# Output projection of row tiles 0 and 1 moved among the heads of the attention's second half, with attended units queued behind the scores

### Which function is being tuned?

```python
x = x + layernorm(attention(layernorm(x)) )          # latent attention, 16 heads
x = x + layernorm(ffn(layernorm(x)))

# attention, per batch (S=2048, D=2048, 16 heads, ranks and head parts of 64)
q   = rms_norm(h @ wq_a) @ wq_b;     ckv = h @ wkv_a
kv  = rms_norm(ckv[..., :64]) @ wkv_b          # k_nope and values of each head
q, k = concat(nope, rope(pe))
out = softmax(q @ k.T * 128**-0.5) @ values
return out.reshape(b, s, 1024) @ wo

# ffn: base matrix, plus the gated sum of the top 2 of 8 rank-16 updates
base   = x @ W.T + b
logits = x @ gate_w.T + gate_b
gates, idx = softmax(top_k(logits, 2))
return base + sum(gates * (x @ lora_A[idx].T) @ lora_B[idx].T)
```

### Which lines change?

The value product of each pair of passes is placed at every odd pass from pass 3, instead of at each pass from 15 to 27 and at 29 and 31. In passes 18 to 30 the output projection of row tiles 0 and 1 is put in as eight pieces of 512 columns, each of eight matmuls, into the PSUM bank of the other pass; VectorE copies each piece to SBUF and takes its statistics. GpSimd does the scaling and residual add of tile 0, and the second norm and transpose of tile 0 are also put before the end of the passes. ScalarE computes the two scale factors of tile 0 between exponentials. The attended units and side jobs become a generator; behind each group of scores it is drawn on by an assumed cost of up to 690 ns, so that products can fall up to five groups behind the scores. After the passes the feed-forward of tile 0 is the first thing, and tile 2's projection is the first projection left. Buffers are laid out anew to make this fit.

```diff
-PAIR_AT = tuple(range(NH - 1, NH + 12)) + (2 * NH - 3, 2 * NH - 1)
+PAIR_AT = tuple(range(3, 2 * NH, 2))
+CHUNK_AT = {(18, 10): (0, 0), (20, 10): (0, 1), (22, 10): (0, 2), (24, 10): (0, 3),
+            (26, 10): (1, 0), (28, 10): (1, 1), (30, 3): (1, 2), (30, 10): (1, 3)}
+CHUNKS = list(CHUNK_AT.values())
+ROOM = 690
+RS_WO_AT, RS_LN2_AT = 141, 160
...
# SyncE, in the loop over pairs, behind the transpose of pair pi
+                if pi == NH // 2:
+                    sp.dma_start(out=xr[0][:, :], in_=x_full[0:128, :]).then_inc(d_xr[0], 16)
+                if pi == NH - 3:
+                    flip2(0)
...
# GpSimd, behind its loads
+            pl.wait_ge(a_rb, 1)
+            pl.wait_ge(d_xr[0], 16)
+            pl.tensor_scalar(y_s[0][:, :], y_s[0][:, :], rstdb[0][:, 0:1], None,
+                             ALU.mult).then_inc(p_y0, 1)
+            pl.wait_ge(p_y0, 1)
+            pl.tensor_tensor(xr[0][:, :], y_s[0][:, :], xr[0][:, :], ALU.add).then_inc(v_x1, 1)
...
# TensorE: attend_unit(u) is the body of attend for one unit, with these waits added
+                        if (i - 1, 10) in CHUNK_AT:
+                            te.wait_ge(v_y0, CHUNKS.index(CHUNK_AT[i - 1, 10]) + 1)
...
+            def beside(first):
+                for u in range(first, NU):
                     i, kt = divmod(u, RT_F)
+                    yield u + 1, 125
+                    attend_unit(u)
                     if kt == (3 if i >= 1 else 6) and i + 2 < 2 * NH:
+                        yield 0, 216
                         query_a(i + 2)
                     if kt == (7 if i >= 1 else 11) and i + 2 < 2 * NH:
+                        yield 0, 216
                         query_b(i + 2)
                     if kt == 11 and i in PAIR_AT:
+                        yield 0, 216
                         value_pair(PAIR_AT.index(i), psO[(i + 1) % 2][:, :], min(i + 3, 2 * NH))
+                    if (i, kt) in CHUNK_AT:
+                        q, c = CHUNK_AT[i, kt]
+                        if CHUNKS.index((q, c)) == 0:
+                            te.wait_ge(d_wo, 16)
+                            te.wait_ge(v_V, NH // 2)
+                        for p in range(8):
+                            yield 0, 218
+                            if p == 0:
+                                te.wait_ge(v_qx, min(i + 3, 2 * NH))
+                                te.wait_ge(v_ob, i)
+                                te.wait_ge(v_y0, CHUNKS.index((q, c)))
+                            mm = project_part(q, psO[(i + 1) % 2], slice(0, 512), c, [p])
+                        mm.then_inc(t_W, 1)
+                yield 1 << 30, 0
...
+            room, past = 0, 6
             for e in range(NG0, NG):
                 scores(e)
-                attend(e - LAG)
-            for g in range(NG - LAG, NG):
-                te.wait_ge(a_exp, g + 1)
-                attend(g)
+                room = min(room, 0) + ROOM
+                while unit <= W * (e - LAG + 1) and (room >= ns or past < W * (e + 2 - NE)):
+                    room -= ns
+                    past = max(past, unit)
+                    unit, ns = next(side)
+            for e in range(NG - LAG, NG):
+                te.wait_ge(a_exp, e + 1)
+                while unit <= min(W * (e + 1), NU):
+                    unit, ns = next(side)
...
-            te.wait_ge(d_wo, 16)
-            te.wait_ge(v_V, NH // 2)
-            project_out(0, psW)
-            te.wait_ge(v_ob, 2 * NH)
-            project_out(1, psF)
             te.wait_ge(d_agw, 16)
             gate(0)
-
+            feed(0, 0)
+            te.wait_ge(v_ob, 2 * NH - 1)
+            feed(0, 1)
+            te.wait_ge(v_ob, 2 * NH)
+            flip_xa(0)
             value_pair(NH - 1, psW[:, 1536:2048], 2 * NH)
...
+            gate(1)
+            te.wait_ge(a_A, 2)
+            te.wait_ge(v_V, NH)
+            project_out(2, psW)
...
# ScalarE
             for e in range(2, NG):
+                if e == RS_WO_AT:
+                    rs_wo(0)
+                if e == RS_LN2_AT:
+                    rs_ln2(0)
                 exponential(e)
...
# VectorE
+            def wo_piece(q, c, ps):
+                k = CHUNKS.index((q, c))
+                ve.wait_ge(t_W, k + 1)
+                ve.tensor_copy(y_s[q][:, c * 512:(c + 1) * 512], ps).then_inc(v_y0, 1)
+                ve.wait_ge(v_y0, k + 1)
+                return vs.after(ve.bn_stats(st6b[q][:, c * 6:(c + 1) * 6],
+                                            y_s[q][:, c * 512:(c + 1) * 512]))
...
+            for i in range(2 * NH):
+                if i >= 1:
+                    heads_out(i - 1)
+                if i + 2 < 2 * NH:
+                    query(i + 2, psO[(i + 1) % 2], psO[(i + 1) % 2])
+                if i == 27:
+                    x1_stats(0, range(0, 1))
+                if i == 28:
+                    x1_mean(0, x1_stats(0, range(3, 4)))
+                if i == 29:
+                    ln2(0)
+                if i == 2 * NH - 1:
+                    wo_mean(1, n)
+                if i in PAIR_AT:
+                    value_out(PAIR_AT.index(i), psO[(i + 1) % 2][:, :])
+                for kt in (3, 10):
+                    if (i, kt) in CHUNK_AT:
+                        n = wo_piece(*CHUNK_AT[i, kt], psO[(i + 1) % 2][:, :])
+                if i == 24:
+                    wo_mean(0, n)
+                if i == 27:
+                    x1_stats(0, range(1, 3))
...
-            for c in range(4):
-                n = wo_stats(0, psW, c)
-            wo_mean(0, n)
-            wo_add(0, psW)
...
+            wo_add(1, y_s[1])
             gate_a(0)
+            gate_b(0)
+            x1_mean(1, x1_stats(1, range(4)))
             value_out(NH - 1, psW[:, 1536:2048])
             ln2(1)
```

More of the change, by code:

```diff
@@ L178, in build_full @@
         cK = kmem.take("cK", [128, RT_F * 65])
-        kmem.take("spare", [128, 14500])
+        y0_at = kmem.at
+        y_s = [kmem.take(f"y_s{i}", [128, D], F32) for i in range(2)]
+        xr0 = kmem.take("xr0", [128, D], F32)
+        ln2b_1 = kmem.take("ln2b1", [128, D])
+        below = Stretch(nc, y0_at, kmem.at)
+        ln2b_0 = below.take("ln2b0", [128, D])
+        lnT2_0 = below.take("lnT2_0", [128, D])
         amem = Stretch(nc, kmem.at, SB_HI)
@@ L195, in build_full @@
         bcat_b = wmem.take("bcat_b", [128, D])
+        st6b = [wmem.take(f"st6b{i}", [128, 24], F32) for i in range(2)]
+        st6c = [wmem.take(f"st6c{i}", [128, 24], F32) for i in range(2)]
+        mvb = [wmem.take(f"mvb{i}", [128, 2], F32) for i in range(2)]
+        mvc = [wmem.take(f"mvc{i}", [128, 2], F32) for i in range(2)]
+        rstdb = [wmem.take(f"rstdb{i}", [128, 1], F32) for i in range(2)]
+        rstdc = [wmem.take(f"rstdc{i}", [128, 1], F32) for i in range(2)]
+        nbw = wmem.take("nbw", [128, RT_O], F32)
         one = Stretch(nc, d0, SB_HI)
@@ L214, in build_full @@
         two = Stretch(nc, a0, qmem.at)
[L215 to L221, removed]
+        xr = [xr0] + [two.take(f"xr{i}", [128, D], F32) for i in range(1, 3)]
+        low = Stretch(nc, b1, y0_at)
+        lnT2 = [lnT2_0, low.take("lnT2_1", [128, D])]
+        ln2b = [ln2b_0, ln2b_1]
+        three = Stretch(nc, kmem.at, d0)
+        xr += [three.take(f"xr{i}", [128, D], F32) for i in range(3, NX)]
         st6f = [three.take(f"st6f{i}", [128, 24], F32) for i in range(2)]
-        mvb = [three.take(f"mvb{i}", [128, 2], F32) for i in range(2)]
-        mvc = [three.take(f"mvc{i}", [128, 2], F32) for i in range(2)]
         mvf = [three.take(f"mvf{i}", [128, 2], F32) for i in range(2)]
-        rstdb = [three.take(f"rstdb{i}", [128, 1], F32) for i in range(2)]
-        rstdc = [three.take(f"rstdc{i}", [128, 1], F32) for i in range(2)]
         rstdf = [three.take(f"rstdf{i}", [128, 1], F32) for i in range(2)]
-        nbw = three.take("nbw", [128, RT_O], F32)
         nbf = [three.take(f"nbf{i}", [128, 1], F32) for i in range(2)]
@@ L278, in build_full @@
         t_V, v_V = sem("t_V"), sem("v_V")
+        v_y0, p_y0 = sem("v_y0"), sem("p_y0")
         p_row = sem("p_row")
@@ L322, in _sync, with flip2 @@
                     load(rt + NXT)
+            def flip2(q):
+                sp.wait_ge(v_ln2, q + 1)
+                if q >= 2:
+                    sp.wait_ge(t_F, 4 * (q - 1))
+                sp.dma_start_transpose(out=lnT2[q % 2][:, :].rearrange("p (t r) -> p t r", r=128),
+                                       in_=ln2b[q % 2][:, :]).then_inc(d_T2[q % 2], 16)
             for pi in range(NH):
@@ L329, in _sync @@
                     in_=Ob[pi % NOB][:, :]).then_inc(d_ob[pi % NOB], 16)
+                if pi == NH // 2:
+                    sp.dma_start(out=xr[0][:, :], in_=x_full[0:128, :]).then_inc(d_xr[0], 16)
+                if pi == NH - 3:
+                    flip2(0)
                 if pi == NH - 2:
                     sp.wait_ge(v_qx, 2 * NH)
-                    for q in range(2):
+                    for q in range(1, 3):
```

(130 more changed lines are left out.)

### What does the profiler show before the change?

How to read it: one execution, slowest core, us unless ns; L and a number is a source line. 1 busy time by engine, 2 the same in 40 slices (tenths; PEclk the granted TensorE clock), 3 DMA queues, 4 the chain that set the end, 5 groups by cost and what they waited for, 6 DMA issues and landing times.

```text
span 570.8 us, 10311 instructions; the slowest of 8 cores (568.3 to 570.8 us)
## 1 busy us (share of the span) xinstructions
PE 470.2 (82%) x4032; PEld 255.0 (45%) x4032; DVE 322.0 (56%) x584; ACT 325.6 (57%) x342; POOL 24.7 (4%) x45
## 2 busy tenths in 40 slices
PE   0238759889989989889889889499999999999792
PEld 0224444355555555555555555244444444444341
DVE  3859883554444444555555532854765857668513
ACT  1436697589999999999999994102021211202112
POOL 3130000080000000000000000000000000000000
PEclk9999788999999999999999999879999999999987
DMA  8999800089999940010010025620514312221212
GB/s 218 269 260 318 262 12 2 1 109 177 176 175 163 175 57 13 10 10 11 10 11 10 11 52 167 207 38 7 178 75 111 148 37 90 95 38 74 38 73 74
DMA packets 36144, 56.57 MB, mean 99 GB/s; under 512 B 27840, under 2 KB 27840, under 8 KB 32000
## 3 DMA queue, kind: packets, MB, share of 16 engines
q1 hardware_dynamic: 30688, 39.86, 24.2%
q0 software_dynamic: 5408, 16.06, 17.5%
HBM read 57.29 MB, written 8.39 MB: 115 GB/s over the span
## 4 chain that ended last, share of the span: by engine, by line
PE 48%; ACT 23%; DVE 15%; DMA 7%; issue 4%; DVEq 1%; SPq 0%; ACTq 0%
ACT eS L827 21%; PE psF L677 19%; PE psW L654 9%; DMA xtmp<-x_full 7%; PE psS L576 7%; DVE u_s L969 3%; DVE QX L968 2%; PE psA L452 2%; DVE st L907 2%; PE psB L460 2%; PE psO L567 2%; DVE QX L974 1%; DVE t_s L972 1%; PE psF L690 1%; PE psF L687 1%
## 5 line engine op out<-in xcount | busy, mean ns | idle before, releaser
L827 ACT ACTIVATE eS<-psS 128x1536 bf16<-128x1536 f32 x171 | 233.0, 1472 | 12.6 <-PE psS L576 10.8
L576 PE MATMUL psS<-QX,cT 128*128 128x512 bf16 x512 | 139.6, 381 | 11.7 <-ACT eS L827 9.7
L677 PE MATMUL psF<-Wt,lnT 128*128 128x512 bf16 x512 | 119.6, 390 | 3.8 <-DVE xr L1130 3.8
L609 PEld LDWEIGHTS psO<-cK,eS 128*128 128x128 bf16 x2048 | 91.0, 98 | 46.2 <-issue 0.6
L609 PE MATMUL psO<-cK,eS 128*128 128x65 bf16 x2048 | 98.5, 193 | 0.5 <-ACT eS L827 0.5
L677 PEld LDWEIGHTS psF<-Wt,lnT 128*128 128x128 bf16 x512 | 50.9, 100 | 66.6 <-issue 10.4
L576 PEld LDWEIGHTS psS<-QX,cT 128*128 128x128 bf16 x512 | 38.1, 97 | 47.0 <-ACT eS L827 21.2
L438 PE MATMUL psP<-ident_b,lnb 128*128 128x128 bf16 x256 | 23.1, 257 | 42.2 <-DVE lnb L922 33.2
L654 PE MATMUL psW<-wo_b,woL 128*128 128x512 bf16 x224 | 49.5, 379 | 3.5 <-ACT a_sb L859 3.5
L1113 DVE BATCH_NORM_STATS2 st6f<-psF 128x6 f32<-128x512 f32 x32 | 21.5, 693 | 50.5 <-PE psF L690 50.5
L907 DVE BATCH_NORM_STATS2 st<-xtmp 128x6 f32<-128x512 f32 x64 | 39.5, 679 | 18.0 <-DMA xtmp<-x_full 18.0
(11 more groups left out here) (121 smaller groups left out, 388.7 us busy)
## 6 DMA issues: line engine op xcount, KB each, us to landing
xtmp<-x_full SPq DMA_DIRECT2D x16, 1024.0 KB, 12.8
Wt<-wt POOLq DMA_DIRECT2D x16, 512.0 KB, 53.7
xr<-x_full SPq DMA_DIRECT2D x8, 1024.0 KB, 6.6
out<-xr SPq DMA_DIRECT2D x7, 1024.0 KB, 4.0
wo_b<-wo POOLq DMA_DIRECT2D x1, 4096.0 KB, 31.1
wqkva_b<-wqkva POOLq DMA_DIRECT2D x1, 1024.0 KB, 15.3
out<-xr SPq DMA_DIRECT2D x4, 256.0 KB, 2.8
agw_b<-agw POOLq DMA_DIRECT2D x1, 544.0 KB, 77.6
```

Of the source, the lines that this page charges most:

```text
L576: mm = te.matmul(psS[buf(e)][:, j * 512:(j + 1) * 512], cT[:, kt * 128:(kt + 1) * 128], QX[i % 3][:, :], start=True, stop=True)
L609: mm = te.matmul(psO[i % 2][:, t * 65:(t + 1) * 65], eS[e % NE][:, j * 512 + t * 128:j * 512 + (t + 1) * 128], cK[:, kt * 65:(kt + 1) * 65 ...
L677: te.matmul(psF[:, c * 512:(c + 1) * 512], lnT2[q % 2][:, t * 128:(t + 1) * 128], Wt_sb[t][:, c * 512:(c + 1) * 512], start=(t == 0), stop ...
L827: ac.activation(eS[e % NE][:, 0:n], psS[buf(e)][:, 0:n], AF.Exp, scale=SCALE).then_inc(a_exp, 1)._wait_ge(t_S, e + 1)
```

### How long did it take before?

| what | us |
|---|---|
| median of 3 runs | 572.37 |
| profiled execution's span, slowest core (core 0) | 570.8 |
| spans of the 8 cores in it | 568.3 to 570.8 |
| TensorE busy | 470.2 (82%) |
| ScalarE busy | 325.6 (57%) |
| VectorE busy | 322.0 (56%) |
| last value products of the attention begin | 349.20 |
| first feed-forward product | 373.42 |

### What was expected?

ScalarE was taken to set the pace through the passes and TensorE alone behind them; 572.4 - 23 (end) + 20.5 (waits) + 4.5 (half clock) + 3 (pieces) = 577.4, so 577 us, with 8 in 10 between 563 and 587.

### Did it help?

Slower: a run takes 4.6% more time than it did.

The changed kernel takes 598.41 us (median of five executions, 596.22 to 601.22), against 572.76 us before (median of five as well): a ratio of 1.0457 with a 95% interval of 1.0434 to 1.0479. It is 26 us slower. The prediction had the direction, at 577 us, but its range ended at 587.

A forecast was written before the change was run, and what follows sets the result against it.

The forecast's parts named there:

- an early product that waits for a transpose slowed by the loads: Early passes: TensorE waits 7.8, 6.8 and 6.8 us for three pairs' transposes, and ScalarE idles about 20.5 us with it.
- the half clock behind them: Early passes: half clock after each stall costs about 1.5 us more, 4.5 us in all.
- Its way to the faster side: Early passes: transposes land sooner or stalls are absorbed, waits shrink to 5 us in all, time 557 us; faster had 0.28.
- The gain behind the passes: After the passes: projections and tile 0's norm gone ahead leave a gate and feed-forward, saving about 23 us.
- an estimated 3: Passes with projection pieces: waits on VectorE and ScalarE's four small activations add 3 us.
- almost no slack: Passes with projection pieces: these leave TensorE almost no free time; no separate size given.
- about a quarter: Through the passes: TensorE waits about a quarter of each 1.37 us group, so moved matmuls can fit there.

### Why the forecast of 577 us had the direction and missed the size

**The main cause of the slowdown is the placing of the value products at every odd pass from pass 3.** Each needs the DMA transpose of its two passes' outputs; the first is wanted 11.8 us after its issue. While the weight loads run, that transpose lands after 18.0 to 18.8 us, and TensorE waits 7.2 us for the first, 19.6 us for three, with the scores behind the wait in the same stream; ScalarE, whose exponentials set the pace through the passes, stands 7.99 us at the first. With this placing alone put into the kernel before, it took 598.5 to 601.1 us in three executions (641.6 in a fourth, with one half of the chip at 0.81), against 576.81: a ratio of 1.0388, some 22 us. With the first eight products moved to passes 10 to 17 in the changed kernel, it took 572.16 us, 4.6 less than the 576.81 before. With the placing alone and the loads held back to 197 us, the transposes ahead of the loads landed in 2.4 to 4.3 us, and the three waits moved to where the loads then were. That step of the prediction, an early product that waits for a transpose slowed by the loads, was right, and within about 1 us in size: 20.5 us of ScalarE's idle time for three waits (21.4 us of TensorE's, measured 19.6) and 4.5 for the half clock behind them, 25 in all, against 23.9 measured on a core without the low clock. Its way to the faster side, transposes that land sooner, did not come about.

The Trainium skill, page "DMA: Bandwidth & Descriptors", section "Queues, rings and completion order", says that each DMA engine goes round-robin between the queue rows with work, a packet at a time. That the transposes share the engines with the loads of another queue agrees with the landings, 2.4 to 4.3 us ahead of the loads and 17.5 in the median of five from 190 to 272 us; that the turns go by packets is shown by no run here.

**The gain behind the passes was right in kind, a little small.** The forecast was 23 us, from two projections gone ahead, a wait for tile 0's norm and transpose that falls away, and the half clock behind it. From the last exponential to the end it went from 222.5 to 196.5 us on core 0, 26.0 less. Of this, 24 lie between the last exponential and tile 1's gate. The gate of tile 0 now runs 2 us after the last exponential, and its feed-forward at full clock (32 matmuls in 7.07 us).

**The step that failed is "an estimated 3" for the passes with projection pieces**, that is, for waits on VectorE and ScalarE's four small activations there. What the starts of the exponentials have above 1.344 us a group rose in passes 18 to 31 from 4.8 to 22.5 us on core 0, 17.7 us more. Two things were in it.

- GpSimd's residual add, 8.2 us in passes 26 and 27, had no term at all. While the add of two SBUF tiles ran for 4.50 us, VectorE's sum of two SBUF tiles that makes the next queries took 4.26 us instead of 0.69; TensorE waited 4.50 us for it and came back at half clock. VectorE's instruction beside it, which reads PSUM, took its usual 0.68. With the scaling and add on VectorE instead, VectorE's write took 0.69 us again, and those two passes fell from 8.5 to 2.4 us. The whole kernel gained only 2.7 us from that (572.16 to 569.43), because the add then stood ahead of a copy that TensorE needed. The Trainium skill, page "SBUF — State Buffer", section "SBUF: two separate sides", says that VectorE and GpSimd share one pair of SBUF ports as an exclusive lock for a whole instruction, where VectorE has two SBUF inputs and GpSimd reads SBUF; the trace agrees, as the write ended 0.55 us behind the add.
- The other passes with pieces have 9.5 us more. The prediction said that they leave TensorE almost no slack, and still gave them, waits and activations together, 3 us. Its "about a quarter" of free time in each group is not in the rows it names; in the kernel before TensorE is busy 106.4 of 120 us from 230 to 350 us, by matmul ends that are modelled. With the add on VectorE and half of the matmuls of each piece left out, the kernel took 563.80 instead of 569.43 us, and 7.2 of 15.1 us of the excess over the kernel before went. Nearly all of that was in passes 26 to 31. In passes 18 to 25, which carry four pieces, only 0.6 went with 16 matmuls. So part of the cost is TensorE's time, and part, in passes 18 to 25 most of it, is something else, of which waits around a piece, such as 0.93 us for the next queries ahead of one, are seen; how it divides stays open.

**A term that the sum lacked is the low clock.** In the five measured executions, two to four cores had 0.903 to 0.914 as their mean granted clock; on core 6 it was 0.81 from 157 to 316 us with breaks at 0.5. At that clock TensorE was busy 103.0 of the 110 us from 200 to 310, against 97.1 on core 0, and core 6 lost some 7 us more in the passes and ended at 595.8 against 586.6 of core 0. In a second set of the same kernel, two executions without the low clock took 589.5 and 589.8, and two with it 598.2 and 599.2.

Put together for a core without the low clock, 572.4 - 26.0 (behind the passes) + 23.9 (early products) + 17.7 (passes with pieces) + 0.8 (passes 0 to 3 and 10 to 17) is 588.8, which closes within 1 us on the executions without it; the low clock is the rest up to 598. Against the forecast's terms, the pieces cost 14.7 us more than the 3 foreseen. The forecast's errors in the gain (3.0) and in the early products (1.1) went the other way and hid 4.1 of it, which was luck. Even without the low clock the time would have been above the stated 587.

What starts the low clock stays open. Long stretches of it are seen in two traces, both of kernels with the three waits, and there first behind the first of them (157 us in the changed kernel, 232 us with the loads held back). One execution of the kernel with the early products alone had means of 0.806 to 0.811 on four cores; its profiled execution had no long stretch, and neither had half of a second set of the changed kernel. None of the 14 executions of the kernel before on the two later chips, nor of the 14 of the three kernels with late products, had a core with a mean below 0.95. That is an association, not a cause that a run isolated. No kernel was run that has such waits without the loads.

### What carries over to other kernels?

When work is moved earlier, ask of each of its inputs not only whether it has been issued but when it lands in the traffic of the new place; take the landing time from the trace of that stretch, and keep the distance from issue to use above it, or the wait will hold whatever shares the stream. Queueing work by an assumed cost smooths cost but not waits: one blocked item stops the items behind it and the scores. Before an idle engine is given work in a busy stage, look in the trace at which of its neighbour's instructions grow beside it, and at what the neighbour must finish then, and count the pace-setting engine's lost time in that stage, not the busy time moved.

### What did the runs show of the hardware that was not expected?

- An elementwise add on GpSimd held up one VectorE instruction with two SBUF inputs from 0.69 to 4.26 us, and did not hold up the one beside it that reads PSUM (0.68 us). GpSimd's scaling of one tile, 5.57 us just before, slowed none: the VectorE instructions beside it took 0.18 to 0.69 us as elsewhere. But all that began beside it read PSUM, so no run shows what it does to one with two SBUF inputs.
- A transpose of head outputs that lands in 2.4 us on quiet queues took up to 19.9 us beside the weight loads, and the late landings followed the loads when they were moved by 81 us.
- The granted clock can be 0.81 on two cores of a die while the two others are without it: with the loads held back, cores 0 and 1 had a mean of 0.907 and cores 2 and 3 0.949 and 0.951. It lasted 160 us in one execution of the changed kernel and was absent in another, and was worth 9 us of the slowest core's time.
- A clock of 0.5 came with each TensorE wait of 4 to 8 us in the passes, for 3.4 to 10.2 us, part of it while TensorE still waited; three score matmuls behind it then took 1.48 us instead of 0.82.
